# Second layer of a four-layer hybrid: mixing computed in both orientations, with the norm's mean and scale applied behind the output projection

## The chip, the cores and the metric

The kernel runs on the 8 cores of one Trainium2 chip. Each core computes one of the 8 images, and no core waits for another. The metric is the device time in microseconds of the slowest core. A core has TensorE (PE; its weight loads are listed apart as PEld), VectorE (DVE), ScalarE (ACT), GpSimd (POOL) and SyncE (SP), which issues the DMAs.

## The reference, cut to what matters

Four layers work on an image of 16x16 tokens with 96 channels. The change is in the second, of which this is the first half:

```
h = _layernorm(x, n1_g, n1_b)
p = h @ w_in + b_in                                   # 96 -> 192 channels
local = depthwise 3x3 convolution of p with k_conv
mixed = 0.25 * (lr + rl + tb + bt) + local            # four exponential scans of local over the image
mixed = _layernorm(mixed, on_g, on_b)                 # over the 192 channels
x = x + (mixed @ w_out + b_out)                       # 192 -> 96 channels
h2 = _layernorm(x, n2_g, n2_b)
m = gelu(h2 @ w1 + b1) @ w2 + b2
return x + m
```

The scans and the sum over them are linear in the tokens, so `mixed` before its norm is a constant 256x256 matrix (`mix`, symmetric) times `local`. With mean u and reciprocal deviation r of a token, `_layernorm(mixed, on_g, on_b) @ w_out` is r times (mixed @ (on_g w_out)), less r u times the column sums of on_g w_out, plus the column sums of on_b w_out.

## The kernel before, in words

All 256 tokens of a core fit one pass. Tiles with tokens on the 128 partitions have two halves, t = 0 and 1; tiles with channels on the partitions hold 256 columns. Nothing loops over data: every engine has its instructions written out in order, and semaphores tie them. An fp32 product shows as two instructions in the trace. All parameters are loaded at the start in eleven packs, in a written order.

A norm is split over engines. VectorE takes statistics and aggregates them (L814, L817), GpSimd raises the variance to the power -0.5 (L1123, helper `rstd_of`), VectorE normalises (L825), TensorE transposes (L329, helper `turn`), and ScalarE (half 0) and VectorE (half 1) copy the transposed halves out of PSUM with the gain and bias (`turned_half`). `keep_warm` (L319) issues filler products of a zero tile while TensorE would wait; `NORM_WAIT` sets their number for each norm.

The second layer runs as follows. After `turn(L1A)` and five fillers TensorE computes the convolution as four sets of products with shifted images (L458), VectorE and ScalarE put these together into `local` (L742, L934 to L943), and TensorE multiplies it by `mix` (L465) into PSUM with tokens on the partitions. Two small products for the later binary layer follow (L472, L473). VectorE norms the result over 192 channels to `mixed` (norm L1M). TensorE runs six fillers, transposes `mixed` in four products (L478) and adds the residual X into the projection's PSUM bank by a product with the identity (L354, `add_residual`). ScalarE and VectorE copy the transposes with on_g and on_b to `mixed_t` (L745, L947). TensorE projects it with w_out (L489). Then VectorE norms the sum straight from PSUM (norm L1B through `norm_update`, which also writes X at L855), and the MLP follows.

GpSimd's order around this is: powers of L1A, three masks, scaling of the first query weights (L1188, L1189), powers of L1M, scaling of the second query weights, powers of L1B.

Of the kernel before, what the change touches and what calls it, by code (L numbers as in the profile page):

```python
# [23 lines left out]
P = 128  # L24
# [90 lines left out]
def build_program(nc):  # L115
# [6 lines left out]
    with ctx:  # L122
        def sb(name, shape, dt=F32):
            return ctx.enter_context(nc.sbuf_tensor(name, shape, dt))

        def sem(name):
            return ctx.enter_context(nc.semaphore(name))
# [7 lines left out]
        def part(n, name, rows=P):  # L135
            lo, hi = spots(PACKS[n])[0][name]
            return pack[n][0:rows, lo:hi]
# [41 lines left out]
        pieces = sb("pieces", [C + 1, PIECES, HH + 2, PAIRS])  # L179
        middle = sb("middle", [P, 3, INNER])  # L180
        local = sb("local", [P, HALVES, INNER])
        mixed = sb("mixed", [P, HALVES, INNER])
        mixed_t = sb("mixed_t", [C, 2, TOK])
        hidden = sb("hidden", [P, NE, HT, TOK])
        q_t, k_t = sb("q_t", [P, 2, TOK]), sb("k_t", [P, 2, TOK])
        nmax = sb("nmax", [P, HALVES, NH])
# [44 lines left out]
        up_filled, hidden_ready, down_filled = sem("up_filled"), sem("hidden_ready"), sem("down_filled")  # L231

        conv_filled, local_ready, mix_filled = sem("conv_filled"), sem("local_ready"), sem("mix_filled")
        turn_m_filled, wout_filled = sem("turn_m_filled"), sem("wout_filled")
        turned_m_act, turned_m_dve = sem("turned_m_act"), sem("turned_m_dve")

        qa_filled, ka_filled, qkb_filled, v_filled = sem("qa_filled"), sem("ka_filled"), sem("qkb_filled"), sem("v_filled")
        q_ready, k_ready, v_ready = sem("q_ready"), sem("k_ready"), sem("v_ready")
# [25 lines left out]
        AV_BANK, REC_BANK, PROJ_BANK = 2, 4, 0  # L264
        DFT_BANK, SPEC_BANK, SPEC_TURN, IDFT_BANK = 6, 1, 4, 2
        MLP_TURN, MLP_UP, MLP_DOWN = (5, 4), 5, 0
        MIX_BANK, WOUT_BANK, SIGN_BANK = 6, 2, 5
        PIECE_BANKS, PIECE_ORDER = (0, 4, 5, 1), (1, 2, 0, 3)
        EUP_BANKS, GATE_BANK = 3, 7
        edown_bank = lambda e, t: EUP_BANKS + HALVES * (e % 2) + t  # L270

        turn_banks = {L0B: MLP_TURN, L1A: (2, 3), L1B: MLP_TURN, A2: (2, 3), F2: (2, 3), A3: (2, 3), MO: (4, 5)}
        QUP_BANK, QDOWN_BANK, QSPREAD_BANK = 5, 1, 3

        idle_bank = {L1A: 6, A2: 3, F2: 4, A3: 0, MO: 6}

        MIX_TURN = (0, 4)

        APART = (L0B, L1A, L1B, A2, F2, A3, MO)
        EARLY = (F2, MO)  # L280
# [32 lines left out]
        def _(pe):  # L313
            mm = nc.tensor.matmul

            def keep_warm(n, bank):

                for _ in range(n):
                    mm(psum[0:WARM, bank, :], warm[:, :], warm[:, :].unsqueeze(1).broadcast_to([P, 512 // WARM, WARM]), start=True, stop=True)  # L319
# [30 lines left out]
            def add_residual(bank, updates, start=False):  # L350

                for t in range(HALVES):
                    pe.wait_ge(x_updated, HALVES * (updates - 1) + t + 1)
                    mm(psum[:, bank + t, 0:C], ident, X[:, t, :], start=start, stop=False)  # L354
# [95 lines left out]


            turn(L1A)
            keep_warm(5, idle_bank[L1A])
            pe.wait_ge(tap_mixed, 2)
            for n, k in enumerate(PIECE_ORDER):
                pe.wait_ge(pieces_ready, n + 1)
# [2 lines left out]
                             tap_w[:, k, dy, :], start=(dy == 0), stop=(dy == 2))  # L459
                ins.then_inc(conv_filled, 1)  # L460

            for h in range(HALVES):
                pe.wait_ge(local_ready, h + 1)
                for t in range(HALVES):
                    ins = mm(psum[:, MIX_BANK + t, 0:INNER], mix[:, h, half(t)], local[:, h, :],  # L465
                             start=(h == 0), stop=(h == HALVES - 1))
                    if h == HALVES - 1:
                        ins.then_inc(mix_filled, 1)

            pe.wait_ge(ones_ready, 1)  # L470
            pe.wait_ge(sign_summed, 2)
            mm(psum[:, SIGN_BANK, 0:QG], ones[0:C, :], qsum[0:C, 0, :], start=True, stop=True)  # L472
            mm(psum[:, SIGN_BANK, QG:2 * QG], ones[:, :], qsum[:, 1, :], start=True, stop=True).then_inc(sign_means_filled, 1)  # L473
            keep_warm(NORM_WAIT[L1M], 4)
            for t in range(HALVES):
                pe.wait_ge(normed_ready, HALVES * L1M + t + 1)
                for k in range(2):
                    ins = nc.tensor.transpose(psum[0:C, MIX_TURN[t] + k, half(t)], mixed[:, t, C * k:C * k + C], ident)  # L478
                ins.then_inc(turn_m_filled, 1)
                if t == 0:  # L480
                    add_residual(WOUT_BANK, UP_L0, start=True)
            keep_warm(1, 6)

            for t in range(HALVES):
                pe.wait_ge(turned_m_act, 2 + t)
                if t:
                    pe.wait_ge(turned_m_dve, 1)
                for k in range(2):
                    ins = mm(psum[:, WOUT_BANK + t, 0:C], mixed_t[:, k, half(t)],  # L489
                             part("l1", "w_out", C)[:, C * k:C * k + C], start=False, stop=(k == 1))  # L490
                    if k == 1:
                        ins.then_inc(wout_filled, 1)
            turn(L1B, (MLP_DOWN, UP_CONV))
            mlp_products(1, L1B)

# [190 lines left out]
        def _(act):  # L686
# [51 lines left out]
            mlp_act(0)  # L738
            act.wait_ge(pack_loaded["l1"], 16)
            turned_half(L1A)  # L740
            act.wait_ge(conv_filled, 1)
            nc.scalar.activation(middle[:, 0, :], psum[:, PIECE_BANKS[1], 0:INNER], ACT.Copy, scale=0.5).then_inc(middle_ready, 1)  # L742
            for t, k in ((0, 0), (0, 1), (1, 0)):
                act.wait_ge(turn_m_filled, t + 1)
                nc.scalar.activation(mixed_t[:, k, half(t)], psum[0:C, MIX_TURN[t] + k, half(t)], ACT.Identity,  # L745
                                     bias=part("l1", "on_b", C)[:, k:k + 1], scale=part("l1", "on_g", C)[:, k:k + 1]
                                     ).then_inc(turned_m_act, 1)
            turned_half(L1B)
            mlp_act(1)

# [55 lines left out]
        def _(dve):  # L806
# [40 lines left out]
            def norm_update(l, bank, filled, count, bias=None):  # L847

                def to_sbuf(halves):
                    for t in halves:  # L850
                        new = psum[:, bank + t, 0:C]
                        if bias is None:
                            ins = nc.vector.tensor_copy(X[:, t, :], new)
                        else:
                            ins = nc.vector.tensor_tensor(X[:, t, :], new, bias, ALU.add)  # L855
                        ins.then_inc(x_updated, 1)

                norm(l, lambda t: psum[:, bank + t, 0:C], to_normed, filled_half(filled, count), to_sbuf)
# [63 lines left out]
            for k, a, b, op in ((1, 1, 2, ALU.add), (2, 2, 1, ALU.subtract), (0, 0, 2, ALU.subtract), (3, 1, 3, ALU.subtract)):  # L922
# [19 lines left out]
            dve.wait_ge(middle_ready, 3)  # L942
            nc.vector.scalar_tensor_tensor(local[:, 1, :], piece(3), -1.0, middle[:, 2, :], ALU.mult, ALU.add  # L943
                                           ).then_inc(local_ready, 1)
            norm(L1M, lambda t: psum[:, MIX_BANK + t, 0:INNER], lambda t: mixed[:, t, :], lambda t: dve.wait_ge(mix_filled, t + 1))
            dve.wait_ge(turn_m_filled, 2)
            nc.vector.tensor_scalar(mixed_t[:, 1, half(1)], psum[0:C, MIX_TURN[1] + 1, half(1)], part("l1", "on_g", C)[:, 1:2],  # L947
                                    part("l1", "on_b", C)[:, 1:2], ALU.mult, ALU.add).then_inc(turned_m_dve, 1)

            dve.wait_ge(sign_means_filled, 1)  # L950
            nc.vector.tensor_scalar(qmean[:, 0, :], psum[:, SIGN_BANK, 0:QG], 1.0 / (G1 * C), None, ALU.mult)
            nc.vector.tensor_scalar(qmean[:, 1, :], psum[:, SIGN_BANK, QG:2 * QG], 1.0 / (G2 * HID), None, ALU.mult
                                    ).then_inc(sign_means, 1)
            norm_update(L1B, WOUT_BANK, wout_filled, 0, part("l1", "b2"))
            turned_half(L1B)

            dve.wait_ge(sign_means, 1)
# [160 lines left out]
        def _(pool):  # L1118
# [71 lines left out]
                                        ).then_inc(wq_scaled, 1)  # L1190

            scale_queries(0)
            rstd_of(L1M)
            pool.wait_ge(pack_loaded["l3"], 16)
            scale_queries(1)
# [123 lines left out]
```

## Time and profile before

| | |
|---|---|
| three runs | 102.13, 102.39 and 105.17 us; median 102.39 |
| profiled execution | 102.33 us, of which the slowest core spans 100.6 |
| spans of the eight cores | 99.3 to 100.6 us |
| busy on the slowest core | PE 91.1, PEld 62.8, DVE 56.9, ACT 37.5, POOL 27.9 us |
| DMA | 6.92 MB, nearly all in the first 25 us |

A span runs from the first to the last instruction of a core; the profiled time also has what lies around it. Busy time includes the fillers, so TensorE's 91% is not its share of useful work. All rows come from the slowest core, core 4, but where another is named. The chain of waits follows back from the last instruction what released each step; the timeline merges neighbouring instructions of one kind and gives, in brackets, the idle time of the engine before them and what ended it.

### The profile page before, as it was taken

The numbers are of one execution on the slowest core, as the hardware profiler recorded it, in microseconds if no ns is written. First come the engines' busy times: TensorE is split into PE (matmuls) and PEld (weight loads), VectorE is DVE, ScalarE is ACT, GpSimd is POOL, SyncE is SP. The second block draws the span as 40 slices with busy tenths as digits, with TensorE's granted clock in tenths as the row PEclk, the third lists the DMA queues.
The fourth block names the chain that finished last, engine by engine and source line by source line (L and its number), as shares of the span: only waits on it lengthen the run. The fifth ranks groups of instructions, "written<-read, shape, count | busy, mean of one in ns | idle before, by whom it ended". The sixth has DMA issues, their size and how long they took to land.

```text
span 100.6 us, 1721 instructions; the slowest of 8 cores (99.3 to 100.6 us)
## 1 busy us (share of the span) xinstructions
PE 91.1 (91%) x630; PEld 62.8 (62%) x630; DVE 56.9 (57%) x193; ACT 37.5 (37%) x112; POOL 27.9 (28%) x56
## 2 busy tenths in 40 slices
PE   6998999998599999999968989896999999999990
PEld 2454556684289675947544866641856864898990
DVE  2419571729665557473993558477465936552251
ACT  5020132150110041763795610821339952475600
POOL 6406977680900434040010120004200104150000
PEclk9999999999999999999999999999955799999998
DMA  1999999999100000000000000000000000000001
GB/s 39 167 261 223 244 231 407 413 307 318 61 0 3 7 0 0 0 0 0 0 3 7 0 0 0 0 0 0 3 7 0 0 0 3 0 0 0 7 0 39
DMA packets 1803, 6.92 MB, mean 69 GB/s; under 512 B 481, under 2 KB 609, under 8 KB 1666
## 3 DMA queue, kind: packets, MB, share of 16 engines
q1 hardware_dynamic: 1794, 6.80, 23.8%
q8 instruction: 5, 0.08, 0.3%
q14 instruction: 4, 0.03, 0.1%
HBM read 6.70 MB, written 0.10 MB: 68 GB/s over the span
## 4 chain that ended last, share of the span: by engine, by line
PE 64%; DVE 11%; POOL 6%; DMA 6%; ACT 5%; issue 4%; SPq 1%; POOLq 0%; DVEq 0%; ACTq 0%
PE psum L319 6%; DMA pack_w_sb<-pack_w 6%; PE psum L658 5%; ACT probs L771 5%; PE psum L649 4%; PE psum L458 4%; PE psum L530 4%; PE psum L540 4%; POOL rstd L1123 4%; PE psum L549 3%; PE psum L514 3%; POOL tap_w L1164 3%; PE psum L329 2%; DVE normed L825 2%; PE psum L354 2%
## 5 line engine op out<-in xcount | busy, mean ns | idle before, releaser
L319 PE MATMUL psum<-warm 128*64 128x512 bf16 x75 | 21.0, 410 | 1.0 <-POOL warm L1134 1.0
L1123 POOL TENSOR_TENSOR rstd<-moments,exponent 128x1 f32<-128x1 f32 x18 | 9.7, 554 | 35.0 <-DVE moments L817 34.9
L319 PEld LDWEIGHTS psum<-warm 128*64 128x64 bf16 x75 | 7.7, 116 | 9.2 <-issue 3.3
L771 ACT ACTIVATE probs<-psum,nmax 128x128 f32<-128x128 f32 (+1 forms) x24 | 9.7, 435 | 3.2 <-DVE nmax L980 3.1
L980 DVE TENSOR_REDUCE nmax<-psum 128x1 f32<-128x128 f32 (+1 forms) x24 | 6.6, 349 | 2.9 <-PE psum L530 2.9
L540 PE MATMUL psum<-ident,probs 128*128 128x128 f32 x36 | 6.5, 325 | 1.2 <-ACT probs L771 1.0
L329 PE MATMUL psum<-ident,normed 128*96 128x128 f32 x14 | 4.3, 309 | 3.3 <-DVE normed L825 3.2
L540 PEld LDWEIGHTS psum<-ident,probs 128*128 128x128 f32 x36 | 4.9, 167 | 3.3 <-ACT probs L771 3.3
L814 DVE BATCH_NORM_STATS2 stats<-psum 128x6 f32<-128x96 f32 (+1 forms) x14 | 3.7, 271 | 5.6 <-PE psum L444 2.0
L704 ACT ACT_TABLE_LOAD x5 | 6.4, 1283 | 0.9 <-PEq L1314 0.8
L799 ACT ACTIVATE hidden<-psum,pack_l_sb 128x256 f32<-128x256 f32 x12 | 5.2, 470 | 3.5 <-PE psum L649 2.0
L1154 POOL TENSOR_TENSOR by_im<-pack_w_sb,spectrum_im 96x576 f32<-96x576 f32 (+1 forms) x3 | 5.4, 1827 | 3.6 <-DMA pack_w_sb<-pack_w 3.6
L329 PEld LDWEIGHTS psum<-ident,normed 128*96 128x96 f32 x14 | 1.7, 124 | 7.5 <-DVE normed L825 7.5
L1203 POOL COPY rec_wide<-rec 128x128 f32<-128x128 f32 (+1 forms) x4 | 1.1, 265 | 18.3 <-DVE rec L993 18.3
L658 PE MATMUL psum<-pack_l_sb,hidden 128*128 128x96 f32 x48 | 6.0, 275 | 0.0
L658 PEld LDWEIGHTS psum<-pack_l_sb,hidden 128*128 128x128 f32 x48 | 5.8, 192 | 0.2
L987 DVE COPY probs_t<-psum 128x384 f32<-128x384 f32 x10 | 5.1, 547 | 0.4 <-PE psum L540 0.4
L1107 DVE SCALAR_TENSOR_TENSOR X<-psum,gates,X 128x96 f32<-128x96 f32 x8 | 2.4, 317 | 5.1 <-PE psum L658 5.0
L771 ACT ACTIVATION_READ_ACCUMULATOR probs<-psum,nmax 128x1 f32 x24 | 5.3, 220 | 0.0
L530 PE MATMUL psum<-k_t,q_t 32*128 32x128 f32 (+1 forms) x48 | 5.0, 441 | 0.2
L880 DVE TENSOR_TENSOR by_re<-pack_w_sb,psum 96x1152 f32<-96x1152 f32 x3 | 4.0, 1349 | 1.9 <-DMA pack_w_sb<-pack_w 1.9
L825 DVE TENSOR_SCALAR normed<-psum,moments,rstd 128x96 f32<-128x96 f32 x12 | 4.5, 377 | 0.8 <-POOL rstd L1123 0.3
(177 smaller groups left out, 164.3 us busy)
## 6 DMA issues: line engine op xcount, KB each, us to landing
pack_l_sb<-pack_l SPq DMA_DIRECT2D x1, 1754.0 KB, 19.4
pack_w_sb<-pack_w SPq DMA_DIRECT2D x2, 432.0 KB, 8.4
pack_l_sb<-pack_l SPq DMA_DIRECT2D x1, 789.5 KB, 14.3
pack_taps_sb<-pack_taps SPq DMA_DIRECT2D x1, 720.0 KB
pack_l_sb<-pack_l SPq DMA_DIRECT2D x1, 674.5 KB, 15.2
pack_w_sb<-pack_w SPq DMA_DIRECT2D x1, 456.0 KB, 6.0
pack_l_sb<-pack_l SPq DMA_DIRECT2D x1, 433.0 KB, 11.2
pack_m_sb<-pack_m SPq DMA_DIRECT2D x1, 337.5 KB, 11.7
```

Source lines behind the costliest of these rows:

```text
L319: mm(psum[0:WARM, bank, :], warm[:, :], warm[:, :].unsqueeze(1).broadcast_to([P, 512 // WARM, WARM]), start=True, stop=True)
L329: nc.tensor.transpose(psum[0:C, turn_banks[l][t], 0:P], normed[:, t, :], ident).then_inc(turn_filled, 1)
L530: ins = mm(psum[:, SCORE_BANKS[h], cols], q_t[rows, u, half(cols.start // P)], k_t[rows, u, moving], start=False, stop=(cols.start > 0))
L540: ins = nc.tensor.transpose(psum[:, PROBS_TURN[h], half(n)], probs[:, h, half(n)], ident)
L658: ins = mm(psum[:, edown_bank(e, t), 0:C], hidden[:, e, k, half(t)], e_w2[:, e, k, :], start=(k == 0), stop=(k == HT - 1))
L704: nc.scalar.activation(idle[:, 1:2], idle[:, 0:1], f)
L771: ins = nc.scalar.activation(probs[:, h, cols], psum[:, SCORE_BANKS[h], cols], ACT.Exp, bias=nmax[:, t, h:h + 1], accum_out=prob_sums[:, t ...
L799: nc.scalar.activation(hidden[:, e, k, :], psum[:, n % EUP_BANKS, 0:TOK], ACT.Gelu, bias=e_b1[:, e, k:k + 1]).then_inc(ehidden_ready, 1)
L825: nc.vector.tensor_scalar(dst(t), src(t), moments[:, l, t, 0:1], rstd[:, l, t:t + 1], ALU.subtract, ALU.mult).then_inc(normed_ready, 1)
L980: ins = nc.vector.tensor_reduce(nmax[:, t, h:h + 1], psum[:, SCORE_BANKS[h], cols], AX.X, ALU.max, negate=True)
L1123: nc.gpsimd.tensor_tensor(rstd[:, l, t:t + 1], moments[:, l, t, 1:2], exponent[:, t:t + 1], ALU.pow).then_inc(rstd_ready, 1)
L1154: nc.gpsimd.tensor_tensor(by_im[:, rows, :], weights, spectrum_im[:, :].unsqueeze(1).broadcast_to(shape), ALU.mult).then_inc(by_im_pool, 1)
```

## The change

TensorE computes the mixing a second time with the operands exchanged, which gives the unnormed mixed image with channels on the partitions (`RAW_BANK`). ScalarE copies it without gain or bias, and TensorE projects it with `scaled_out` = on_g w_out. The first orientation stays, for the statistics alone. Column sums of on_g w_out and on_b w_out are computed by four products in place of three of the five fillers ahead of the convolution, and copied out by ScalarE. GpSimd adds the second of them to X (`x_biased`). VectorE makes `shift` = x_biased - r u (column sums) and, behind the projection, `x_mixed` = r (projection) + shift. It takes the statistics of the next norm from `x_mixed`, normalises from it, and writes X = x_mixed + b2. The normalisation of `mixed`, its transposes, their four copies with gain and bias, the residual product and seven fillers are gone. Declarations of tiles and semaphores are left out below where they say nothing more.

```diff
-        mixed = sb("mixed", [P, HALVES, INNER])
         mixed_t = sb("mixed_t", [C, 2, TOK])
+        scaled_out, column_sums = sb("scaled_out", [C, 2, C]), sb("column_sums", [P, 2, C])
+        x_biased, shift, x_mixed = (sb(n, [P, HALVES, C]) for n in ("x_biased", "shift", "x_mixed"))
...
-        MIX_BANK, WOUT_BANK, SIGN_BANK = 6, 2, 5
+        MIX_BANK, WOUT_BANK, SIGN_BANK, RAW_BANK, SUMS_BANK = 6, 0, 5, 2, 7
+        w_out = part("l1", "w_out", C).rearrange("p (k c) -> p k c", k=2)
...
             turn(L1A)
-            keep_warm(5, idle_bank[L1A])
+            for n, name in enumerate(("on_g", "on_b")):
+                for k in range(2):
+                    ins = mm(psum[:, SUMS_BANK, C * n:C * n + C],
+                             part("l1", name, C)[:, k:k + 1].broadcast_to([C, P]), w_out[:, k, :],
+                             start=(k == 0), stop=(k == 1))
+            ins.then_inc(sums_filled, 1)
+            keep_warm(2, idle_bank[L1A])
             pe.wait_ge(tap_mixed, 2)
...
+            pe.wait_ge(sums_copied, 1)
...
+            for k in range(2):
+                for h in range(HALVES):
+                    ins = mm(psum[0:C, RAW_BANK + k, 0:TOK], local[:, h, C * k:C * k + C], mix[:, h, :],
+                             start=(h == 0), stop=(h == HALVES - 1))
+                ins.then_inc(raw_filled, 1)
...
-            keep_warm(NORM_WAIT[L1M], 4)
+            pe.wait_ge(out_scaled, 2)
             for t in range(HALVES):
-                pe.wait_ge(normed_ready, HALVES * L1M + t + 1)
                 for k in range(2):
-                    ins = nc.tensor.transpose(psum[0:C, MIX_TURN[t] + k, half(t)], mixed[:, t, C * k:C * k + C], ident)
-                ins.then_inc(turn_m_filled, 1)
-                if t == 0:
-                    add_residual(WOUT_BANK, UP_L0, start=True)
-            keep_warm(1, 6)
-
-            for t in range(HALVES):
-                pe.wait_ge(turned_m_act, 2 + t)
-                if t:
-                    pe.wait_ge(turned_m_dve, 1)
-                for k in range(2):
-                    ins = mm(psum[:, WOUT_BANK + t, 0:C], mixed_t[:, k, half(t)],
-                             part("l1", "w_out", C)[:, C * k:C * k + C], start=False, stop=(k == 1))
-                    if k == 1:
-                        ins.then_inc(wout_filled, 1)
+                    pe.wait_ge(raw_copied, k + 1)
+                    ins = mm(psum[:, WOUT_BANK + t, 0:C], mixed_t[:, k, half(t)], scaled_out[:, k, :],
+                             start=(k == 0), stop=(k == 1))
+                ins.then_inc(wout_filled, 1)
...
             turned_half(L1A)
+            for k in range(2):
+                nc.scalar.activation(scaled_out[:, k, :], w_out[:, k, :], ACT.Copy, scale=part("l1", "on_g", C)[:, k:k + 1]
+                                     ).then_inc(out_scaled, 1)
+            act.wait_ge(sums_filled, 1)
+            nc.scalar.activation(column_sums[:, :, :], psum[:, SUMS_BANK, 0:2 * C].rearrange("p (n c) -> p n c", n=2), ACT.Copy
+                                 ).then_inc(sums_copied, 1)
...
-            for t, k in ((0, 0), (0, 1), (1, 0)):
-                act.wait_ge(turn_m_filled, t + 1)
-                nc.scalar.activation(mixed_t[:, k, half(t)], psum[0:C, MIX_TURN[t] + k, half(t)], ACT.Identity,
-                                     bias=part("l1", "on_b", C)[:, k:k + 1], scale=part("l1", "on_g", C)[:, k:k + 1]
-                                     ).then_inc(turned_m_act, 1)
+            for k in range(2):
+                act.wait_ge(raw_filled, k + 1)
+                nc.scalar.activation(mixed_t[:, k, :], psum[0:C, RAW_BANK + k, 0:TOK], ACT.Copy).then_inc(raw_copied, 1)
...
-            norm(L1M, lambda t: psum[:, MIX_BANK + t, 0:INNER], lambda t: mixed[:, t, :], lambda t: dve.wait_ge(mix_filled, t + 1))
-            dve.wait_ge(turn_m_filled, 2)
-            nc.vector.tensor_scalar(mixed_t[:, 1, half(1)], psum[0:C, MIX_TURN[1] + 1, half(1)], part("l1", "on_g", C)[:, 1:2],
-                                    part("l1", "on_b", C)[:, 1:2], ALU.mult, ALU.add).then_inc(turned_m_dve, 1)
+            for t in range(HALVES):
+                dve.wait_ge(mix_filled, t + 1)
+                nc.vector.bn_stats(stats[:, L1M, t, 0:6], psum[:, MIX_BANK + t, 0:INNER]).then_inc(stats_ready, 1)
+            for t in range(HALVES):
+                dve.wait_ge(stats_ready, HALVES * L1M + t + 1)
+                nc.vector.bn_aggr(moments[:, L1M, t, :], stats[:, L1M, t, :]).then_inc(moments_ready, 1)
+            dve.wait_ge(x_biased_ready, 1)
+            for t in range(HALVES):
+                dve.wait_ge(rstd_ready, HALVES * L1M + t + 1)
+                nc.vector.tensor_scalar(shift[:, t, :], column_sums[:, 0, :], moments[:, L1M, t, 0:1], rstd[:, L1M, t:t + 1],
+                                        ALU.mult, ALU.mult).then_inc(shift_ready, 1)
+                dve.wait_ge(shift_ready, t + 1)
+                nc.vector.tensor_tensor(shift[:, t, :], x_biased[:, t, :], shift[:, t, :], ALU.subtract).then_inc(normed_ready, 1)
+
+            def add_mixed(t):
+
+                dve.wait_ge(wout_filled, t + 1)
+                dve.wait_ge(normed_ready, HALVES * L1M + t + 1)
+                nc.vector.scalar_tensor_tensor(x_mixed[:, t, :], psum[:, WOUT_BANK + t, 0:C], rstd[:, L1M, t:t + 1],
+                                               shift[:, t, :], ALU.mult, ALU.add).then_inc(x_mixed_ready, 1)
+                dve.wait_ge(x_mixed_ready, t + 1)
+
+            def add_bias(halves):
+
+                for t in halves:
+                    nc.vector.tensor_tensor(X[:, t, :], x_mixed[:, t, :], part("l1", "b2"), ALU.add).then_inc(x_updated, 1)
 
             dve.wait_ge(sign_means_filled, 1)
             nc.vector.tensor_scalar(qmean[:, 0, :], psum[:, SIGN_BANK, 0:QG], 1.0 / (G1 * C), None, ALU.mult)
             nc.vector.tensor_scalar(qmean[:, 1, :], psum[:, SIGN_BANK, QG:2 * QG], 1.0 / (G2 * HID), None, ALU.mult
                                     ).then_inc(sign_means, 1)
-            norm_update(L1B, WOUT_BANK, wout_filled, 0, part("l1", "b2"))
+            norm(L1B, lambda t: x_mixed[:, t, :], to_normed, add_mixed, add_bias)
             turned_half(L1B)
...
             scale_queries(0)
+            pool.wait_ge(sums_copied, 1)
+            pool.wait_ge(x_updated, HALVES * UP_L0)
+            nc.gpsimd.tensor_tensor(x_biased[:, :, :], X[:, :, :], column_sums[:, 1, :].unsqueeze(1).broadcast_to(
+                [P, HALVES, C]), ALU.add).then_inc(x_biased_ready, 1)
             rstd_of(L1M)
```

## Rows read from the trace of the kernel before

**Rows 1.** Spans and mean granted clock of three cores.

```profile
core 3: 100.0 us, clock 0.995
core 4: 100.6 us, clock 0.963
core 5: 99.5 us, clock 1.000
```

**Rows 2.** Chain of waits: start us, length us, engine, result, line, instructions.

```profile
26.91 1.20 PE psum L319 x5
28.11 4.10 PE psum L458 x24
...
33.58 0.12 PE psum L472 x2
33.70 0.22 PE psum L473 x2
...
36.69 1.06 PE psum L489 x8
...
38.95 0.31 PE psum L329
39.27 0.42 PE psum L354 x4
...
90.69 1.32 PE psum L649 x6
```

**Rows 3.** Timeline of VectorE: start, length in us, engine, line, operation, operands.

```profile
37.34 0.27 DVE L814 BATCH_NORM_STATS2 stats<-psum 128x6 f32<-128x96 f32 x1 [0.40 <-PE psum L489]
...
38.20 0.38 DVE L855 TENSOR_TENSOR X<-psum,pack_l_sb 128x96 f32<-128x96 f32 x2
38.52 0.38 DVE L825 TENSOR_SCALAR normed<-psum,moments,rstd 128x96 f32<-128x96 f32 x1
```

**Rows 4.** Windows of core 4: us, busy PE, PEld, DVE, ACT, POOL, granted clock.

```profile
24.00:28.00 4.00, 2.47 (x11) 0.89 (x9) 3.18 (x12) 0.46 (x1) 2.67 (x7) 1.00 0.34 126
36.00:40.00 4.00, 3.98 (x25) 2.47 (x24) 2.58 (x12) 1.35 (x4) 1.18 (x3) 1.00 0.00 0
68.00:72.00 4.00, 3.15 (x19) 1.95 (x18) 2.42 (x10) 0.40 (x2) 1.69 (x3) 1.00 0.01 2
72.00:80.00 8.00, 7.88 (x49) 5.79 (x48) 5.42 (x19) 5.97 (x28) 0.29 (x1) 0.57 0.01 2
```

**Rows 5.** Timelines of VectorE, ScalarE and GpSimd, in brackets the idle time before.

```profile
27.57 0.97 DVE L923 TENSOR_TENSOR pieces<-image 97x144 f32<-97x144 f32 x4
...
29.32 0.33 ACT L742 ACTIVATE middle<-psum 128x192 f32<-128x192 f32 x1 [2.38 <-PE psum L458]
...
34.16 1.09 POOL L1123 TENSOR_TENSOR rstd<-moments,exponent 128x1 f32<-128x1 f32 x2 [6.42 <-DVE moments L817]
```

**Rows 6.** Groups by line and shape: count, busy us, mean ns, idle before.

```profile
L649 PE MATMUL psum<-normed_t,pack_l_sb 96*128 96x256 f32 x18 | 4.5, 388 | 0.0
...
L825 DVE TENSOR_SCALAR normed<-X,moments,rstd 128x96 f32<-128x96 f32 x4 | 1.3, 319 | 1.3 <-POOL rstd L1123 1.3
...
L1131 POOL TENSOR_TENSOR X<-X,pack_l_sb 128x192 f32<-128x192 f32 x2 | 1.1, 557 | 0.4 <-DVE normed L825 0.4
...
L759 ACT ACTIVATE k_t<-psum 128x256 f32<-128x256 f32 x2 | 0.8, 384 | 2.9 <-PE psum L514 2.9
...
L489 PEld LDWEIGHTS psum<-pack_l_sb,mixed_t 96*128 96x128 f32 x8 | 1.0, 191 | 0.2 <-ACT mixed_t L745 0.2
```

**Rows 7.** Timeline of VectorE at the update ahead of the last attention.

```profile
67.41 0.32 DVE L1058 SCALAR_TENSOR_TENSOR X<-qy,qscale,X 128x96 f32<-128x96 f32 x1
67.77 0.26 DVE L814 BATCH_NORM_STATS2 stats<-X 128x6 f32<-128x96 f32 x1
68.06 0.20 DVE L817 BATCH_NORM_AGGREGATE moments<-stats 128x2 f32<-128x9 f32 x1
68.17 0.33 DVE L1045 TENSOR_SCALAR qy<-psum,qtop,qlow 128x96 f32<-128x96 f32 x1
```

More of the change, by code:

```diff
@@ L233, in build_program @@
         conv_filled, local_ready, mix_filled = sem("conv_filled"), sem("local_ready"), sem("mix_filled")
-        turn_m_filled, wout_filled = sem("turn_m_filled"), sem("wout_filled")
-        turned_m_act, turned_m_dve = sem("turned_m_act"), sem("turned_m_dve")
+        raw_filled, raw_copied, wout_filled = sem("raw_filled"), sem("raw_copied"), sem("wout_filled")
+        out_scaled, sums_filled, sums_copied = sem("out_scaled"), sem("sums_filled"), sem("sums_copied")
+        x_biased_ready, shift_ready, x_mixed_ready = sem("x_biased_ready"), sem("shift_ready"), sem("x_mixed_ready")
         qa_filled, ka_filled, qkb_filled, v_filled = sem("qa_filled"), sem("ka_filled"), sem("qkb_filled"), sem("v_filled")
@@ L275, in build_program @@
         idle_bank = {L1A: 6, A2: 3, F2: 4, A3: 0, MO: 6}
-        MIX_TURN = (0, 4)
         APART = (L0B, L1A, L1B, A2, F2, A3, MO)
```

## The prediction

> **What bounds the kernel now.** I read the spans of the cores first. The slowest, core 4, takes 100.6 us; core 5, with the same program, 99.5 [rows 1]. The chain of waits over the second layer is next: from the transposes of its first norm on it is one serial line [rows 2]. TensorE has filler products until 28.11, then the convolution and the mixing until 33.58, two small products for sign means, fillers while the mixed image is normed, transposes, the output projection (36.69 to 37.75), fillers while its result is normed, and the next transpose at 38.95. There are two norms in this stretch, and each sends the work from TensorE to VectorE, GpSimd, VectorE and back. VectorE's timeline shows the second [rows 3]: statistics of half 0 begin at 37.34 and its normalisation at 38.52, which is 1.18 us with the update of X inside. Whatever follows in the kernel depends on this, so what is gained or lost here reaches the end. The granted clock is full in the changed stretch, and falls to half for a time in the last attention, on core 4 and not on core 5 [rows 1, 4].
>
> **The change, part by part, in core 4's times.**
>
> Column sums. Three fillers go: five take 1.20 us [rows 2], so 3 x 0.24 = 0.72 us. Four products come. The output projection's four products are 8 instructions in 1.06 us [rows 2], also of 96 columns behind 128-column weights, so the sums take 8 x 0.1325 = 1.06. VectorE builds the convolution's four operands from 27.57 on in 0.97 us [rows 5], so the first is there at about 27.9 and TensorE is already late at 28.11. Nothing hides the difference: +0.34 us. Bounds: the residual product passes 4 such instructions in 0.42 [rows 2], which gives 8 x 0.105 = 0.84, or +0.12; with nothing overlapped, 8 weight loads of 0.191 [rows 6] give 1.53, or +0.81. I take the projection's step because shape and operands are nearest. The Trainium skill (TensorE: Matmul & The Clock Gate, "LDWEIGHTS (loading the stationary operand)") lets a load's time go by its columns at 1.2 GHz; for 128 columns that is an estimate of 107 ns, by which the sums would cost 0.85 us and the time would be 102.2. The trace's loads of that width last 191 ns, so the sum stands.
>
> Scaled weights and the copy of the column sums, on ScalarE. Two activations of 96x96 (at most 0.38 each, by the copy of 128x256 [rows 6]) and one of 128x192 (0.33 [rows 5]). ScalarE idles 2.38 us before 29.32 [rows 5], so it is free from 26.94. The column sums are there at about 28.1 and copied by 28.5; the next work comes at 29.66. Cost nothing; without that cover, up to 1.1 us ahead of the convolution's first copy. TensorE's new wait for this copy stands ahead of mixing, with everything on TensorE behind it, some 4 us later, and doesn't hold.
>
> Biased input on GpSimd: one 128x192 addition, 0.56 us [rows 6], queued ahead of the norm's powers. GpSimd idles 6.42 us before 34.16 [rows 5], so it is free from 27.74 and done with this at about 29.1. Cost nothing; otherwise the powers behind it would wait. SP's queue and the DMAs are untouched.
>
> Transposed mixing. Mixing ends at 33.58 + 0.34 = 33.92. The 4 added products are 8 instructions of 256 columns; six of that size take 1.32 us [rows 2], 0.22 each. Issue of the first four ends at 34.80, of the last at 35.68. An instruction lasts 0.39 [rows 6], so the result comes 0.16 later, and 0.05 passes from engine to engine (a normalisation that ends at 38.90 [rows 3] starts a transpose at 38.95). A copy of 256 columns takes 0.38 [rows 6]: the two are done at 35.39 and 36.27. The sign products (0.34 [rows 2]) fill 35.68 to 36.02, two projection instructions 36.02 to 36.28. TensorE then waits until 36.32. Half 0 is issued by 36.59 and with 0.14 of tail and 0.05 reaches VectorE at 36.78; half 1 at 37.31. Before, VectorE got half 0 at 37.34 [rows 3]. So the product is **0.56 us earlier**: 0.90, less the 0.34 above. What goes for it is 7 fillers, 4 transposes, 4 copies, the normalisation of 128x192 and 4 residual instructions.
>
> Mean and scale behind the projection. Powers end at 35.25 [rows 5] + 0.34 = 35.59; two shift pairs and the sign means then occupy VectorE until about 36.4. That is 0.4 us before the product, so it is hidden; without that cover each tenth late costs a tenth. But VectorE now makes x_mixed ahead of each half's statistics. The update of X ahead of the last attention has that pattern: from it to the statistics 0.36 us, from there to aggregation 0.29, from aggregation to the next operation 0.11 [rows 7]. Half 0: 36.78, 37.14, 37.43; half 1: 37.54, 37.90, 38.19; bias additions from 38.30, taking 0.32 as the two X updates do from 38.20 to 38.52 [rows 3]; normalisation at 38.62. It reads SBUF, 0.32 us [rows 6] instead of 0.38, and ends at 38.94; before, at 38.90. So of the 0.56 VectorE gives back 0.66 - 0.06 = 0.60.
>
> Sum: +0.34 - 0.90 + 0.60 = **+0.04 us**. The profiled execution took 102.33 with a span of 100.6, so 1.73 lies around it; its time is 0.06 below the median of 102.39. 102.33 + 0.04 = 102.4. By the bounds of the sums this case reaches from 102.2 to 102.8, and with a tenth or two in the steps from queue to queue from 102.0.
>
> **The rivals.**
>
> The sums are hidden. Should they run in slack ahead of the convolution, the 0.34 goes: 102.0. Against it, the chain passes straight from fillers to convolution [rows 2]. Chance 0.08.
>
> The norm still sets the projection's end. If the shift pairs take longer than I count, VectorE starts on x_mixed late; the 0.4 us of cover used up and 0.3 beyond it gives 102.7. For it: four small operations stand where two normalisations were. Chance 0.08.
>
> The fall of the clock in the last attention stays away on every core. Cores 4 and 5 differ by it, and by 1.1 us of span [rows 1]. Without it the slowest would be core 3 at 100.0 [rows 1]: 100.0 + 1.73 + 0.04 = 101.8. Chance 0.08.
>
> Slower: the clock falls behind the new projection. TensorE now ends that at 37.12, its five fillers at 38.32, and waits until 38.99: 0.7 us idle where before the fillers reached to the transpose [rows 2], and ten fillers of the stretch are gone. A fall lasts 8 x (1 - 0.57) / 0.5 = 6.9 us at 1.2 instead of 2.4 GHz [rows 4]. In attention it cost 1.1; here MLP and query products follow, so that up to half of the 6.9 could be lost: +1.1 to +3.4, in the middle 2.3, or 104.7. One core is enough. It decides once the granted clock of 38 to 46 drops below 1.00 on any core. Against it: ahead of this layer's convolution TensorE is busy 2.47 of 4 us and keeps its clock; for it: with 3.15 of 4 the clock fell soon after [rows 4]. The Trainium skill (TensorE: Matmul & The Clock Gate, "The HAM clock gate (the "warmup" mystery)") calls the throttled state the default that activity lifts, which speaks against taking fillers out; the rows bear it out in one stretch and not in the other. Chance 0.06.
>
> The change not doing what it says would mean the norm's normalisation and transposes staying; the diff removes both, so I give that nothing.
>
> **How the numbers follow.** The forecast has 0.70 and is 102.4. The range 101.6 to 103.1 takes in its bounds and the first three rivals, and leaves out the clock and the tails. Two per cent, about what a measurement of this kernel can tell from no change, is 2.05 us, so below 100.3 or above 104.4. No case reaches the first: 0.02 for what I have not seen. Over half of the clock rival lies above the second, and with something for an unseen stall slower gets 0.05. Within: 0.93.
>
> **What would show it.** Right: sums and fillers together some 1.5 us between the transposes and the convolution; eight 256-column instructions in 1.8 us behind mixing; x_mixed of half 0 some 2.9 us behind the end of mixing, where the statistics came 3.8 behind it; 1.8 us from x_mixed to the normalisation; a short idle of TensorE ahead of the next transpose. Wrong: column sums that don't move the convolution; x_mixed that waits for the shift and not for TensorE; a clock below 1.00 between 34 and 46; or a time outside the range with the stretch from convolution to the next transpose unchanged.

## The result, and the profile after

The changed kernel is slower. Its median is 105.36 us over 4 executions (104.87 to 106.51), against 102.26 us for the kernel before; the ratio is 1.0263 with an interval of 1.0168 to 1.0359. So it is slower beyond the noise, but these runs don't show that the loss exceeds two per cent. Run once more with other kernels it gave 1.021 (0.991 to 1.051). Ratios, and the times beside them in the experiments, leave out executions with one die over 1% slower than the other or over 1.5% above the fastest of the same kernel; as each of these has at least one core with a fallen clock (mean below 0.99), the counts of fallen cores go over all executions.

The profiled execution took 105.32 us. The first view is the span and mean granted clock of its cores, as in [rows 1]; three of the eight:

```profile
core 1: 103.6 us, clock 0.966
core 2: 99.4 us, clock 0.998
...
core 7: 102.9 us, clock 0.959
```

The spans are no longer alike. Core 2 takes 99.4 us, which is what the cores of the kernel before with a full clock took or a little less. Core 1, the slowest, takes 103.6 with a lower mean clock. Seven of the eight cores have a mean clock below 0.98. The profile of core 1 shows when; these lines are TensorE's busy tenths and its granted clock, in 40 slices of 2.59 us:

```profile
PE   6993999999499999799997998989699699899991
...
PEclk9999999999955799999999999999999999999999
```

The clock falls in the twelfth slice, where TensorE is busy nine tenths or more, and is back in the fifteenth: 2.4 GHz, then 1.2, then 2.4 again. The windows of cores 1 and 2 set a core with the fall beside one without (columns as in [rows 4], with the line that names them):

```profile
core 1: us, PE busy (x) PEld busy (x) DVE busy (x) ACT busy (x) POOL busy (x), PEclk, DMA share, GB/s
24.00:28.00 4.00, 2.48 (x15) 1.40 (x15) 3.43 (x11) 0.39 (x2) 1.80 (x6) 1.00 0.32 133
28.00:36.00 8.00, 8.00 (x31) 7.02 (x30) 2.93 (x10) 1.26 (x5) 1.44 (x4) 0.57 0.00 0
...
core 2: us, PE busy (x) PEld busy (x) DVE busy (x) ACT busy (x) POOL busy (x), PEclk, DMA share, GB/s
24.00:28.00 4.00, 2.48 (x16) 1.50 (x14) 3.18 (x13) 1.02 (x4) 2.67 (x7) 1.00 0.33 130
28.00:36.00 8.00, 8.00 (x47) 7.09 (x46) 4.52 (x17) 1.30 (x4) 2.23 (x4) 1.00 0.01 3
```

From 28 to 36 us both are busy all the time, but core 1 has a mean clock of 0.57 and gets 31 matrix instructions done where core 2 does 47. Ahead of it, from 24 to 28, the two rows are alike for TensorE, and so is the row of the kernel before for that time [rows 4]: 2.48 against 2.47 of 4 us. The row from 28 to 36 of the kernel before, on its core 4, has the full clock:

```profile
28.00:36.00 8.00, 8.00 (x50) 6.98 (x50) 4.56 (x15) 0.58 (x2) 1.84 (x4) 1.00 0.01 3
```

In this execution of the changed kernel six cores fall in this place, beginning from 27.5 to 28.5 us. Core 2 doesn't, and core 7 fell earlier (from 12.6 us on, behind a wait of TensorE for a DMA that ended at 11.26).

What lies there is shown by the chain of waits on core 1 (columns as in [rows 2]):

```profile
28.04 1.25 PE psum L456 x8
29.30 0.99 PE psum L320 x2
30.29 6.53 PE psum L465 x24
36.82 1.37 PE psum L473 x8
...
43.06 0.31 PE psum L330
```

These are the column sums (L456), the two fillers (L320) and the convolution (L465). The convolution takes 6.53 us where it took 4.10 [rows 2]. On this core the fall begins at 28.4 us, among the sums, which take 1.25 us here. From the sums to the next norm's transpose it is 43.06 - 28.04 = 15.02 us. On core 2, at full clock:

```profile
27.07 0.87 PE psum L456 x8
27.93 0.55 PE psum L320 x2
28.48 4.10 PE psum L465 x24
32.58 1.37 PE psum L473 x8
33.95 1.73 PE psum L480 x8
...
36.02 0.60 PE psum L491 x4
...
36.65 0.33 DVE x_mixed L968
...
38.83 0.31 PE psum L330
```

Sums 0.87, fillers 0.55, convolution 4.10 as before, mixing (L473) 1.37, the added products (L480) 1.73, and the transpose at 38.83, 11.76 us from the sums. Counted the same way, the kernel before takes 38.95 - 26.91 = 12.04 [rows 2]. So the new way is 0.28 us **shorter** where the clock holds, and this fall costs 15.02 - 11.76 = 3.26 us, of which 6.53 - 4.10 = 2.43 in the convolution and the rest in the sums and fillers ahead of it. One core with it is enough for the time.

VectorE and TensorE of core 2 around the projection, from the timeline (columns as in [rows 3]; in brackets the idle time before and what ended it):

```profile
36.09 0.26 DVE L962 TENSOR_TENSOR shift<-x_biased,shift 128x96 f32<-128x96 f32 x1
...
36.34 0.15 DVE L979 TENSOR_SCALAR qmean<-psum 128x5 f32<-128x5 f32 x1
...
36.65 0.32 DVE L968 SCALAR_TENSOR_TENSOR x_mixed<-psum,rstd,shift 128x96 f32<-128x96 f32 x1 [0.15 <-PE psum L491]
...
38.45 0.32 DVE L830 TENSOR_SCALAR normed<-x_mixed,moments,rstd 128x96 f32<-128x96 f32 x1
...
38.83 0.31 PE L330 MATMUL psum<-ident,normed 128*96 128x128 f32 x1 [0.57 <-DVE normed L830]
```

VectorE is through with shift and sign means when it takes up x_mixed at 36.65, and waits the last 0.15 us for TensorE. TensorE idles 0.57 us ahead of the transpose.

### The profile page after: what moved, and what is told of

Same layout as the page of the kernel before. It is cut to its first block, busy times and chain, and to the rows that moved or that the text cites. A ratio compares the mean times of both kernels' runs of the same rounds, so it can differ in the third digit from the quotient of the medians.

```text
span 103.6 us, 1728 instructions; the slowest of 8 cores (99.4 to 103.6 us)
## 1 busy us (share of the span) xinstructions
PE 91.3 (88%) x628; PEld 63.7 (61%) x628; DVE 57.0 (55%) x196; ACT 37.8 (36%) x114; POOL 28.6 (28%) x57
## 4 chain that ended last, share of the span: by engine, by line
PE 56%; DVE 13%; ACT 10%; DMA 7%; POOL 6%; issue 4%; SPq 1%; POOLq 0%; DVEq 0%; ACTq 0%
ACT probs L776 9%; DMA pack_w_sb<-pack_w 7%; PE psum L465 6%; PE psum L659 5%; PE psum L650 4%; POOL rstd L1150 4%; PE psum L320 3%; PE psum L550 3%; PE psum L515 3%; POOL tap_w L1191 3%; DVE normed L830 2%; PE psum L330 2%; PE psum L531 2%; DVE stats L819 2%; PE psum L398 2%
## 5 line engine op out<-in xcount | busy, mean ns | idle before, releaser
L1150 POOL TENSOR_TENSOR rstd<-moments,exponent 128x1 f32<-128x1 f32 x18 | 9.8, 556 | 36.8 <-DVE moments L822 28.3
L320 PE MATMUL psum<-warm 128*64 128x512 bf16 x65 | 19.0, 424 | 1.0 <-POOL warm L1161 1.0
L320 PEld LDWEIGHTS psum<-warm 128*64 128x64 bf16 x65 | 6.7, 119 | 8.3 <-issue 3.3
L541 PEld LDWEIGHTS psum<-ident,probs 128*128 128x128 f32 x36 | 3.7, 140 | 5.4 <-ACT probs L776 5.4
L465 PEld LDWEIGHTS psum<-tap_w,pieces 97*128 97x128 f32 x24 | 6.3, 287 | 0.8 <-issue 0.8
L465 PE MATMUL psum<-tap_w,pieces 97*128 97x192 f32 x24 | 6.6, 458 | 0.0
L819 DVE BATCH_NORM_STATS2 stats<-psum 128x6 f32<-128x96 f32 x10 | 2.5, 252 | 4.5 <-PE psum L445 2.0
## 6 DMA issues: line engine op xcount, KB each, us to landing
pack_m_sb<-pack_m SPq DMA_DIRECT2D x1, 337.5 KB, 12.9
```

The source lines that it names most:

```text
L465: ins = mm(psum[:, PIECE_BANKS[k], 0:INNER], pieces[:, k, dy:dy + HH, :].rearrange("p y x -> p (y x)"), tap_w[:, k, dy, :], start=(dy == 0 ...
L541: ins = nc.tensor.transpose(psum[:, PROBS_TURN[h], half(n)], probs[:, h, half(n)], ident)
L1150: nc.gpsimd.tensor_tensor(rstd[:, l, t:t + 1], moments[:, l, t, 1:2], exponent[:, t:t + 1], ALU.pow).then_inc(rstd_ready, 1)
```

## The experiments

For these one number is needed beside the time: how many cores fell at all, with a mean clock below 0.99. In the profiles a fall of some microseconds from 2.4 to 1.2 GHz gives a mean of 0.983 or less; the fall at the very end, where TensorE is done, leaves 0.992 or more. In the kernel before, 81 of 480 cores had fallen (60 executions, 14 of them without any fall) and the others had a median span of 99.6 us; in the changed kernel 33 of 80 (10 executions, none without a fall), with 99.3. This number doesn't say where a core fell; the profiles do, each for one execution, and their falls are put side by side after the last experiment.

**1. The kernel before with two fillers ahead of the convolution.**

```diff
             turn(L1A)
-            keep_warm(5, idle_bank[L1A])
+            keep_warm(2, idle_bank[L1A])
```

> The kernel before, with two fillers instead of five between the transposes of the layer's first norm and the convolution; nothing else changed. Theory F (the three missing fillers let TensorE's clock fall in the convolution): granted clock 0.5 in the convolution on most cores, its 24 instructions in 6 to 7.4 us instead of 4.1, time about 105. Theory S (the small column-sum products that stand in their place let it fall, not the lack of fillers): clock 1.00 in the convolution, which starts up to 0.2 us sooner, time 102.0 to 102.4. Theory L (the fall was luck of those executions and hangs on neither): as S.

Measured: ratio 1.032 (1.014 to 1.049), 17 of 32 cores fallen. In the profile five cores have 0.79 of the clock from 28 to 36 us. The chain of core 0, one of them:

```profile
27.49 0.32 DVE pieces L923
27.81 0.14 issue
27.95 5.82 PE psum L458 x24
```

and of core 5, which held:

```profile
27.55 0.32 DVE pieces L923
27.86 0.14 issue
28.00 4.14 PE psum L458 x24
```

The convolution starts at the same time behind the same operand, and takes 5.82 or 4.14 us. So three fillers fewer are enough for the fall, without any of the rest of the change. Theories S and L fall as they stood. But TensorE now idles behind the two fillers until the operand is there, as the timeline of core 0 shows:

```profile
27.95 5.82 PE L458 MATMUL psum<-tap_w,pieces 97*128 97x192 f32 x24 [0.56 <-DVE pieces L923]
```

In the changed kernel the sums fill that time, there is no such idle, and the clock falls all the same. So this run doesn't clear the sums: it doesn't say whether they would have held the clock as fillers do.

**2. The kernel before with the sums in place of three fillers.**

```diff
             turn(L1A)
+            (the four column-sum products)
-            keep_warm(5, idle_bank[L1A])
+            keep_warm(2, idle_bank[L1A])
```

> The kernel before, with the four column-sum products in place of three of the five fillers ahead of the convolution, as in the changed kernel; their result is not used and all else stays as before. Theories F and S: clock 0.5 in the convolution on most cores, time 105 to 105.5. Theory L: clock 1.00, and the convolution 0.2 us later than before (as on the one core of the changed kernel that did not fall), time 102.5.

Inconclusive by itself, as there is no ratio. Its six executions took 105.36 to 108.02 us with 23 of 48 cores fallen, and in the profiled one two cores fall in this place, at 27.9 and 29.2 us. That agrees with F and S.

**3. The changed kernel with five fillers behind the sums.**

```diff
             ins.then_inc(sums_filled, 1)
-            keep_warm(2, idle_bank[L1A])
+            keep_warm(5, idle_bank[L1A])
```

> The changed kernel with five fillers instead of two behind the column sums. Theory F: clock 1.00 in the convolution on all cores; the undisturbed core of the changed kernel took 0.27 us less from transposes to transposes than before, and three fillers add 0.72, so 102.3 - 0.27 + 0.72 = 102.8. Theory S: the fall stays, 0.5 in the convolution on most cores, time 105.5 or more. Theory L: anything between 102.8 and 106 with no regard to place.

Measured: ratio 1.023 (1.013 to 1.034), 104.03 to 105.28 us, 12 of 32 cores fallen. This is against theory F as it stood (102.8 us and no fall): the fillers are back and a third of the cores still fall somewhere. Core 0, at full clock:

```profile
27.02 0.87 PE psum L456 x8
27.89 1.20 PE psum L320 x5
29.09 4.10 PE psum L465 x24
```

and core 4, where the fall begins among the fillers:

```profile
28.50 0.87 PE psum L456 x8
29.36 2.01 PE psum L320 x5
31.38 4.92 PE psum L465 x24
```

Five fillers take 2.01 us instead of 1.20, and the convolution 4.92. Core 4 and the other core that fell here, core 1, had also fallen at 12.5 to 12.7 us, and the six others held their clock throughout. So the profile shows no fall here on a core that had not fallen before, and where the ten other falls of the count lie isn't known.

**4. The changed kernel with the sums moved.**

```diff
+            pe.wait_ge(pack_loaded["l1"], 16)
+            (the four column-sum products, with sums_filled)
             turn(L1A)
-            (the four column-sum products, with sums_filled)
-            keep_warm(2, idle_bank[L1A])
+            keep_warm(5, idle_bank[L1A])
```

> The changed kernel with the column sums moved ahead of the layer's first norm, where TensorE idles 1.3 us, and five fillers ahead of the convolution as in the kernel before. Theories F and S: clock 1.00 in the convolution on all cores; the 0.22 us that sums and fillers took more than five fillers is gone too, so 102.3 - 0.27 - 0.22 = 101.8. Theory L: the fall still shows in some executions.

Measured: ratio 0.995 (0.990 to 1.000), 101.18 to 102.14 us, 9 of 80 cores fallen, the others with a median span of 99.1. TensorE's timeline on core 5:

```profile
23.14 1.06 PE L456 MATMUL psum<-pack_l_sb 96*128 96x96 f32 x8
24.13 1.27 PE L320 MATMUL psum<-warm 128*64 128x512 bf16 x5
25.81 0.31 PE L330 MATMUL psum<-ident,normed 128*96 128x128 f32 x1 [0.42 <-DVE normed L831]
...
26.57 1.27 PE L320 MATMUL psum<-warm 128*64 128x512 bf16 x5
```

The sums (L456) and five fillers now fill the wait ahead of the norm's first transpose down to 0.42 us of idle, and five fillers stand behind the transposes. No core falls in the convolution. Two of its cores:

```profile
core 5: 98.7 us, clock 1.000
...
core 7: 100.0 us, clock 0.963
```

Core 7 fell in the last attention, and set the time. The expected 101.8 came out: it is the median over all ten executions. With everything behind the mixing as in the changed kernel, the loss is gone; so it isn't in the transposed mixing, the shift or x_mixed.

**5. The kernel before with the wait filled, and two fillers ahead of the convolution.**

```diff
-NORM_WAIT = {L0B: 3, L1A: 5, ...
+NORM_WAIT = {L0B: 3, L1A: 10, ...
...
-            keep_warm(5, idle_bank[L1A])
+            keep_warm(2, idle_bank[L1A])
```

> The kernel before, with two fillers ahead of the convolution and five more in the wait for the layer's first norm, where TensorE idles 1.3 us; TensorE issues two fillers more than before over the stretch, but three fewer behind the transposes. Theory G (the clock hangs on what TensorE does over the whole stretch from the down-projection to the convolution): clock 1.00 in the convolution on all cores, convolution up to 0.2 us sooner, time 101.9. Theory P (only what stands directly ahead of the convolution holds it): falls in the convolution as with two fillers alone, on 5 of 8 cores or so, time 103.5 to 105.5.

Measured: ratio 0.997 (0.973 to 1.020), 101.62 and 101.91 us, 6 of 32 cores fallen, which is the share of the kernel before and not that of experiment 1 (17 of 32). In the profile no core falls here, though TensorE idles 0.56 us ahead of the convolution as in experiment 1. The three fillers that were missing there aren't missed when the wait before the transposes is full. This is for G and against P.

**6. The changed kernel with the sums moved and two fillers.** Experiment 4 with `keep_warm(2, ...)` for `keep_warm(5, ...)` behind the transposes.

> The changed kernel with the column sums ahead of the layer's first norm and its own two fillers ahead of the convolution; against the version with five fillers there, three fillers fewer. Theory G: the sums fill 0.9 us of the wait as fillers would, clock 1.00, and the convolution starts 0.2 us sooner than with five fillers: 101.6. Theory P: clock 0.5 in the convolution on most cores, time 104 to 105.5. Theory S' (small fp32 products don't count as fillers do): falls as under P here, though the gap filled with fillers holds.

Measured: ratio 1.004 (0.987 to 1.021), 101.91 to 102.86 us, 8 of 32 cores fallen. In the profile three of the four falls lie at 12 to 18 us, ahead of the change, and one in the convolution, on core 3:

```profile
27.16 0.32 DVE pieces L929
...
27.62 5.82 PE psum L466 x24
```

The convolution takes 5.82 us there and 4.14 on the other seven cores. Between G and P, nearer to G, and not settled by so few.

**7. Experiment 4 with three more fillers in the last attention's norm.**

```diff
-NORM_WAIT = {... A3: 4, ...}
+NORM_WAIT = {... A3: 5, ...}
...
                         add_residual(*opened, start=True)
+                    if t == 0 and l == A3:
+                        keep_warm(2, idle_bank[A3])
```

> The changed kernel with the sums moved and five fillers ahead of the convolution, and three more fillers in the waits of the last attention's norm, one ahead of its transposes and two between them. If the late fall of 6.8 us at 72 us comes from TensorE's idle 0.85 us there, it goes on all cores, the slowest core is near 99.4 and the time 101.1. If it doesn't hang on that idle time, one or two cores fall there as before and the time is 101.8.

Measured: ratio 0.997 (0.977 to 1.016), 101.19 to 102.44 us, 2 of 32 cores fallen. All eight cores of the profile have full clock from 72 to 80 us, which on core 0 reads (columns as in [rows 4], where core 4 had 0.57):

```profile
72.00:80.00 8.00, 6.83 (x68) 3.96 (x65) 5.97 (x20) 5.60 (x28) 0.53 (x2) 1.00 0.01 2
```

This agrees with the late fall hanging on the idle time there; with one execution profiled and one or two such falls in eight cores before, it is not shown. The profile of experiment 12, which lacks these three fillers, has no fall there either.

**8. The kernel before with the same three fillers.** The edit of experiment 7.

> The kernel before with the same three fillers in the last attention's norm. If the late fall comes from that idle time, no core falls at 72 us and the time is 101.7 (slowest core 100.0), so that the changed kernel with the sums moved is 0.5 us better without any fall on either side. Otherwise 102.3, with a fall on one or two cores.

Inconclusive, as there is no ratio. Its four executions took 102.93 to 104.87 us with 5 of 32 cores fallen. In the profile no core falls at 72 us; one falls at 13 to 20.

**9. Experiment 7 with fillers in two more waits.** `NORM_WAIT` is 6 for L1A instead of 5, and 7 for L1B instead of 5.

> The version with moved sums and three more fillers in the last attention, with one more filler in the wait for this layer's first norm and two more in the wait behind the new projection, where TensorE idles 0.6 us. The cores without a fall stay at a median span of 99.1 us; if idle stretches of under a microsecond still let some fall, the share of fallen cores (mean clock below 0.99) goes below the 11 of 100 of the moved sums alone, to 5 or less, and the time is 101.0 to 101.5, ratio 0.985 to 0.995. If the falls that are left are those at the start, where TensorE waits for DMA, the share stays at 5 to 11 and the time at 101.8.

Measured: ratio 0.998 (0.990 to 1.006), 101.10 to 102.55 us, 12 of 96 cores fallen, the others at 99.1 us. The share did not come down: it was 9 of 80 with the moved sums alone and 5 in 100 or less was hoped for. Nor did the ratio: the three fillers more buy nothing that these runs can tell.

**10. The changed kernel again.**

> The changed kernel once more, on the same chip as the others of this call. If the fall belongs to the change: about half of the cores with a mean clock below 0.99 (16 of 32 before), the others at a median span of 99.3 us, time 105. If it was luck of the first executions: a share of fallen cores like the kernel before (29 of 160) and a time of 102.1.

Measured: 104.47 and 104.50 us, ratio 1.021 (0.991 to 1.051), 17 of 48 cores fallen. That is less than in the first executions (16 of 32) and twice the share of the kernel before (81 of 480), and in the profile two cores fall at 28.2 to 28.3 us, in the same place. The fall belongs to the change.

**11. The changed kernel with five fillers ahead of the sums.**

```diff
             turn(L1A)
+            keep_warm(5, idle_bank[L1A])
             (the four column-sum products, with sums_filled)
-            keep_warm(2, idle_bank[L1A])
```

> The changed kernel with five fillers ahead of the column sums, which then stand directly ahead of the convolution; the same work as in the version with sums and then five fillers (12 of 32 cores fallen), in the other order. If the stretch of small fp32 products behind the norm's wait is what lets the clock fall, the fillers coming first hold it: under 15 of 100 cores fallen, time 102.8 without falls. If the fall is over the extra work or the length of the stretch, or comes from the start of the kernel, a third of the cores fall here too, time 104 to 105.

Measured: ratio 1.005 (0.996 to 1.014), 102.24 to 103.02 us, 9 of 80 cores fallen. The chain of core 5:

```profile
26.75 1.20 PE psum L320 x5
27.94 1.06 PE psum L457 x8
29.00 3.93 PE psum L465 x24
```

The same products as in experiment 3 in the other order, and fewer cores fall (9 of 80 against 12 of 32); in the profile none falls in this place. What is left is the time of three more fillers: the cores without a fall take 100.1 us, 0.8 more than in the changed kernel.

**12. Experiment 4 again.**

> The changed kernel with the sums ahead of the layer's first norm and five fillers ahead of the convolution, once more with more rounds. If its cores without a fall are 0.5 us ahead of those of the kernel before (99.1 against 99.6) and it falls no more often, the ratio is 0.995 with an interval below 1. If the gain is eaten by falls elsewhere, which both kernels have, the interval holds 1.

Measured: ratio 0.997 (0.991 to 1.004), 101.24 to 102.66 us, 13 of 96 cores fallen, the others at 99.1. Better than the changed kernel; against the kernel before the interval now holds 1. The 14 executions of the kernel before in which no core fell took 101.56 to 102.64 us, the 7 of this version 101.18 to 101.75, so the half microsecond is there where nothing falls.

**Where the falls lie.** Cores whose clock falls between 27 and 30 us in the profiled executions, by what stands between the transposes and the convolution:

| behind the transposes | profiled | cores that fall here |
|---|---|---|
| five fillers at once | the kernel before; experiments 4, 7, 8, 9, 11, 12 | 0 of 56 |
| two fillers, then idle | experiment 1 | 5 of 8 |
| two fillers, then idle, the wait ahead of the transposes filled | experiments 5, 6 | 0 of 8, 1 of 8 |
| sums, then two fillers | the changed kernel twice; experiment 2 | 10 of 24 |
| sums, then five fillers | experiment 3 | 2 of 8, both fallen before |

## Why the prediction was wrong

The step that failed is the first term. "Three fillers go" was priced as time alone, 0.72 us off TensorE's line, and the sums as what takes its place. What the fillers did for the clock behind them was not in the sum. What the runs showed in its place is a fall to 1.2 GHz in this stretch, on six of eight cores in the profile; it cost 3.26 us on core 1. Experiment 1 shows that three fillers fewer bring it by themselves (1.032), experiments 4 and 11 that it goes when five fillers stand behind the transposes at once, with all the rest of the change in place.

- **The rival of the clock** had the right mechanism, the right mark (a clock below 1.00 on one core) and nearly the right price: 3.26 us at its upper end of 3.4. But it was put behind the new projection, "the granted clock of 38 to 46", where no core of the profile fell though TensorE idles 0.57 us there (0.7 expected). It came from 28 to 36. That the price fits is in part luck, as it was worked out for other products. I had taken rows of 24 to 28 [rows 4] as proof that this stretch holds its clock, and did not see that the change takes fillers out of that very stretch. Nor does the busy time of such a row tell a fall: 2.48 of 4 us stands ahead of both the falling core 1 and the holding core 2. Its chance of 0.06 was far too low: with 8 cores, of which the slowest counts, a fall on two cores in five (33 of 80) leaves hardly an execution without one, and there was none in ten.
- **The warning against taking fillers out.** On core 1 the clock stood at 0.57 behind a stretch with fewer fillers; in the kernel before, behind the same stretch with five, it stood at 1.00. The Trainium skill (TensorE: Matmul & The Clock Gate, "The HAM clock gate (the "warmup" mystery)") says that the throttled state is the default and activity lifts it; the trace agrees in part, as six cores fell where fillers were taken out, but they were at 1.2 GHz with TensorE busy the whole time. The rule spoke against taking fillers out, and should have weighed more than the row that I set against it.
- **Column sums.** +0.34 was the term; core 2 took 0.87 + 0.55 = 1.42 instead of 1.20, so +0.22. The eight instructions ran at 0.109 us, at the lower bound from the residual product (0.105), not at the projection's 0.1325. The Trainium skill (TensorE: Matmul & The Clock Gate, "LDWEIGHTS (loading the stationary operand)"), which I had set aside, gave an estimate of 0.85 us; the trace agrees with it here. In experiment 11 the chain gives them 1.06, but the convolution behind them only 3.93: together 4.99, against 0.87 + 4.10 = 4.97 on core 2, so that they cost no more there.
- **Transposed mixing.** 1.73 us of added products (1.76 expected); x_mixed 36.65 - 33.95 = 2.70 us behind the end of mixing (36.78 - 33.92 = 2.86 expected). The mechanism was right; the steps between the engines came out a little shorter. (By its own rows the prediction's 0.16 from an issue to its result is 0.39 - 0.22 = 0.17.)
- **The covers held.** VectorE ended shift and sign means at 36.49 and then waited for TensorE; the cover was 0.15 us, not 0.4. ScalarE's and GpSimd's new work stayed hidden.
- **Mean and scale on VectorE.** 38.45 - 36.65 = 1.80 us from x_mixed to the normalisation (1.84 expected).

So the sum without the clock was +0.04 and measured -0.28 on core 2: 0.12 from the sums, 0.16 from the projection's path and 0.04 from VectorE.

**What stays open.** The stretch counts (experiment 5 against 1). The order of sums and fillers seems to count (11 against 3), but in experiment 3 only two falls are placed, both on cores that had fallen before. Which property of TensorE's work decides isn't shown. The convolution's products keep TensorE busy all the time and yet did not hold the clock up in experiment 1; nor did the small fp32 products that took the fillers' time in the changed kernel. Why some cores fall and others hold with the same rows is open too.

## What to carry to other kernels

A filler's price is not its time: before fillers are traded for useful products, ask which wait they follow and what clock the next long stretch has, and look at every core, since the slowest sets the time. Useful work that must be added was better put into the wait itself, with the fillers left behind it (experiment 4). And where the metric is the slowest of eight cores, a fall that each core risks with a chance of two in five is paid nearly every time; even the kernel before, at 81 of 480, has a fallen core in 46 of 60 executions.

## What the runs showed of the hardware that was not expected

A stretch with TensorE busy the whole time can be the one that runs at half clock: 8.00 of 8 us busy at 0.57, with 2.48 of 4 us busy ahead of it both on a core that fell and on one that held. The same instructions in another order changed the share of fallen cores from 12 of 32 to 9 of 80. And the kernel before has falls of its own, 81 of 480 cores: in its profile on two cores in the last attention, from 72 us on, and in that of experiment 8, which has the same start, on one core from 12.9 us on. 14 of its 60 executions had none.
